# Attention projections as three single-pass products, and scores ahead of the weight transposes

### What is the reference?

```python
x = x + conv_ref(_ln_c(x), ...)            # LayerNorm over the 256 channels
# inside conv_ref, x is (8, 64, 64, 256), 8 heads of 32:
q = x @ Wq.T + bq
k = (x @ Wk.T + bk) * scaling
v = x @ Wv.T + bv
lepe = conv5x5_depthwise(v) + blepe
attn_w = softmax(einsum('bhqnd,bhknd->bhnqk', qr, kr) + mask_w)   # along a row
v1 = einsum('bhnqk,bhknd->bhqnd', attn_w, vr)
attn_h = softmax(einsum('bqwnd,bkwnd->bwnqk', qr, kr) + mask_h)   # along a column
out = (einsum('bwnqk,bkwnd->bqwnd', attn_h, v1) + lepe) @ Wo.T + bo
# then LayerNorm and a feed-forward layer of 8 experts, one for each token
```

### Which lines change?

Wq, Wk and Wv are each held as two float32r tiles: the high half is the float32r copy, and the low half is the raw weight less the high half, both made once at the start by VectorE. The transposed x is held the same way: ScalarE's copy out of PSUM now writes float32r (`xT_high`), and a new VectorE operation, placed between the mask addition and the maxima of a step, writes PSUM less the high half (`xT_low`). Each projection becomes high x high, low weight x high x, and high weight x low x, 12 single-pass matmuls with one accumulation over the bank. The x transposes of a step also wait until the low half of the step before is out. In TensorE's program for the rows stage, the scores of step s now stand ahead of the weight transposes of step s-1. The raw weights are loaded into buffers that the stage uses later (`xn`, `xb_st`), and routing tables not used in the rows stage move to the memory of the columns stage (left out below).

```diff
@@ -234,8 +226,10 @@
                 x_in = sbr("x_in", [P, 2, TT, C])
                 xb_st = sbr("xb_st", [P, 2, TT, C])
                 xn = sbr("xn", [P, 2, TT, C])
-                xnT = sbr("xnT", [P, KC, ST])
-                wq_sb, wk_sb, wv_sb = (sbr(n, [P, KC, C]) for n in ("wq_sb", "wk_sb", "wv_sb"))
+
+                xT_high, xT_low = (sbr(n, [P, KC, ST], F32R) for n in ("xT_high", "xT_low"))
+                wq_hl, wk_hl, wv_hl = ([sbr(f"{n}_{part}", [P, KC, C], F32R) for part in ("high", "low")]
+                                       for n in ("wq", "wk", "wv"))
                 bq_sb = sbr("bq_sb", [P, KC])
                 bk_sb = sbr("bk_sb", [P, KC])
                 bv_sb = sbr("bv_sb", [P, C])
...
@@ -305,7 +307,8 @@
         v_stored = [sem(f"v_stored{n}") for n in range(2)]
         v1_stored = [sem(f"v1_stored{n}") for n in range(2)]
         stat1, eps1, rstd1, xn_ready, xb_ready = (sem(n) for n in ("stat1", "eps1", "rstd1", "xn_ready", "xb_ready"))
-        xT_ready, xnT_done = sem("xT_ready"), sem("xnT_done")
+        xT_ready, xnT_done, xT_low_done = sem("xT_ready"), sem("xnT_done"), sem("xT_low_done")
+        rows_split = sem("rows_split")
         q_ready, k_ready, v_ready = sem("q_ready"), sem("k_ready"), sem("v_ready")
         q_done, k_done, v_done = sem("q_done"), sem("k_done"), sem("v_done")
...
@@ -397,8 +400,9 @@
         @block.sync
         def _(sp):
-            for dst, src in ((wq_sb, wqT), (wk_sb, wkT), (wv_sb, wvT), (wo_sb, woT), (gw_sb, gate_w)):
-                sp.dma_start(dst[:, :, :], src.rearrange("(c p) n -> p c n", p=P)).then_inc(consts, 16)
+            for dst, src in ((xn[:, 0], wqT), (xn[:, 1], wkT), (xb_st[:, 0], wvT), (wo_sb[:, :, :], woT),
+                             (gw_sb[:, :, :], gate_w)):
+                sp.dma_start(dst, src.rearrange("(c p) n -> p c n", p=P)).then_inc(consts, 16)
             for dst, src in ((bq_sb, bq), (bk_sb, bk)):
                 sp.dma_start(dst[:, :], src.rearrange("(c p) -> p c", p=P),
                              allow_slow_non_contiguous=True).then_inc(consts, 16)
...
@@ -642,17 +646,18 @@
                 return last
             def by_rows(s):
-                q = s.plus(-1)
-                if q.valid:
-                    weights_T(q.index, r_ex)
                 if s.valid:
                     need(pe, q_done, s.index + 1)
                     need(pe, k_done, s.index + 1)
                     scores(s.index, r_q[:, s.par], r_k[:, s.par])
+                q = s.plus(-1)
+                if q.valid:
+                    weights_T(q.index, r_ex)
                 q = s.plus(2)
                 if q.valid:
                     need(pe, xn_ready, q.index + 1)
                     need(pe, xnT_done, q.index)
+                    need(pe, xT_low_done, q.index)
                     four_transposes(ps_p[0], xn[:, q.par]).then_inc(xT_ready, 1)
                 q = s.plus(-1)
                 if q.valid:
...
@@ -661,19 +666,26 @@
                 q = s.plus(2)
                 if q.valid:
                     need(pe, xnT_done, q.index + 1)
-                    for bank, wt, taken, ready in ((1, wq_sb, q_done, q_ready), (2, wk_sb, k_done, k_ready)):
+
+                    terms = [(0, xT_high, c) for c in range(KC)] + [(1, xT_high, c) for c in range(KC)] + [
+                        (0, xT_low, c) for c in range(KC)]
+                    for bank, wt, taken, ready in ((1, wq_hl, q_done, q_ready), (2, wk_hl, k_done, k_ready)):
                         need(pe, taken, q.index)
-                        for m in range(KC):
-                            for c in range(KC):
+                        for k, (part, x_, c) in enumerate(terms):
+                            if bank == 1 and k == 2 * KC:
+                                need(pe, xT_low_done, q.index + 1)
+                                settle(pe)
+                            for m in range(KC):
                                 last = nc.tensor.matmul(ps_p[bank][:, ST * m:ST * m + ST],
-                                                        wt[:, c, P * m:P * m + P], xnT[:, c, :],
-                                                        start=(c == 0), stop=(c == KC - 1))
+                                                        wt[part][:, c, P * m:P * m + P], x_[:, c, :],
+                                                        start=(k + m == 0), stop=(k == 3 * KC - 1 and m == 1))
                         last.then_inc(ready, 1)
                     need(pe, v_done, q.index)
-                    for t in range(TT):
-                        for c in range(KC):
-                            last = nc.tensor.matmul(ps_p[3][:, C * t:C * t + C], xnT[:, c, P * t:P * t + P],
-                                                    wv_sb[:, c, :], start=(c == 0), stop=(c == KC - 1))
+                    for k, (part, x_, c) in enumerate(terms):
+                        for t in range(TT):
+                            last = nc.tensor.matmul(ps_p[3][:, C * t:C * t + C], x_[:, c, P * t:P * t + P],
+                                                    wv_hl[part][:, c, :], start=(k + t == 0),
+                                                    stop=(k == 3 * KC - 1 and t == 1))
                     last.then_inc(v_ready, 1)
             looped_steps(pe, 2, 1, by_rows, settle)
...
@@ -851,7 +863,7 @@
                 if q.valid:
                     need(act, xT_ready, q.index + 1)
                     need(act, v_ready, q.index)
-                    nc.scalar.activation(xnT[:, :, :].rearrange("p c t -> p (c t)"), ps_p[0][:, :], ACT.Copy
+                    nc.scalar.activation(xT_high[:, :, :].rearrange("p c t -> p (c t)"), ps_p[0][:, :], ACT.Copy
                                          ).then_inc(xnT_done, 1)
                 q = s.plus(1)
                 if q.valid:
...
@@ -977,6 +989,13 @@
             nc.vector.tensor_scalar(bk_sb[:, :], bk_sb[:, :], SCALING, None, ALU.mult).then_inc(bk_scaled, 1)
             dve.wait_ge(made, 5)
+            for (high, low), raw in ((wq_hl, xn[:, 0]), (wk_hl, xn[:, 1]), (wv_hl, xb_st[:, 0])):
+                nc.vector.tensor_copy(high[:, :, :], raw).then_inc(rows_split, 1)
+            dve.wait_ge(rows_split, 3)
+            for (high, low), raw in ((wq_hl, xn[:, 0]), (wk_hl, xn[:, 1]), (wv_hl, xb_st[:, 0])):
+                nc.vector.tensor_tensor(low[:, :, :], raw, high[:, :, :].bitcast(F32), ALU.subtract
+                                        ).then_inc(rows_split, 1)
+            dve.wait_ge(rows_split, 6)
             dve.wait_ge(r_ready, 5)
             dve.wait_ge(table_cleared, 16 * CLEAR_DMAS)
...
@@ -999,7 +1018,7 @@
                 ins.then_inc(chain, 1)
                 dve.wait_ge(chain, linked())
-            def soft(turn, m, sc, mx):
+            def masked(turn, m, sc):
                 need(dve, s_ready, turn + 1)
                 need(dve, e_ready, turn)
...
@@ -1007,6 +1026,8 @@
                     sc[:, :, :].rearrange("p (a r) k -> p a r k", r=LINES),
                     ps_s[:, :, :].rearrange("p i (c r k) -> p (i c) r k", c=KC, k=64),
                     masks[:, m, :, :].unsqueeze(2).broadcast_to([P, 4, LINES, 64]), ALU.add).then_inc(s_taken, 1)
+
+            def maxima(turn, sc, mx):
                 dve.wait_ge(s_taken, turn + 1)
                 link(nc.vector.tensor_reduce(mx[:, :], sc[:, :, :], AX_X, ALU.max))
                 nc.vector.tensor_scalar(mx[:, :], mx[:, :], -1.0, None, ALU.mult).then_inc(mx_done, 1)
...
@@ -1108,7 +1129,17 @@
                     need(dve, x_load[q.par], 16 * (q.turn + 1))
                     stats(x_in[:, q.par], 0, TT, stat1)
                 if s.valid:
-                    soft(s.index, 0, r_sc, r_max)
+                    masked(s.index, 0, r_sc)
+                q = s.plus(2)
+                if q.valid:
+                    need(dve, xnT_done, q.index + 1)
+                    need(dve, v_ready, q.index)
+                    settle(dve)
+                    nc.vector.tensor_tensor(xT_low[:, :, :].rearrange("p c t -> p (c t)"), ps_p[0][:, :],
+                                            xT_high[:, :, :].rearrange("p c t -> p (c t)").bitcast(F32),
+                                            ALU.subtract).then_inc(xT_low_done, 1)
+                if s.valid:
+                    maxima(s.index, r_sc, r_max)
                 q = s.plus(-1)
                 if q.valid:
                     need(dve, v1_stored[q.par], 32 * q.turn)
...
@@ -1157,7 +1188,8 @@
                     normalised(LAST + q.index, c_rec, o2[:, q.par].rearrange(
                         "p (t r) (d n) -> p t r n d", r=2, n=PARITY))
                 if s.valid:
-                    soft(LAST + s.index, 1, c_sc, c_max)
+                    masked(LAST + s.index, 1, c_sc)
+                    maxima(LAST + s.index, c_sc, c_max)
                 q = s.plus(-4)
                 if q.valid:
                     need(dve, rstd2, q.index + 1)
...
@@ -1391,6 +1423,7 @@
```

(17 more changed lines are left out.)

### Where does the old version spend its time?

One profiled execution on the slowest core, in us unless ns is written; L12 is line 12 of the kernel. 1 busy time (PEld: TensorE's weight loads), 2 busy tenths in 40 slices (PEclk: granted clock), 3 DMA queues, 4 the chain that ended last, 5 costly groups with the idle time before them and its releaser, 6 DMA issues.

```text
span 4782.9 us, 136864 instructions
## 1 busy us (share of the span) xinstructions
PE 4197.8 (88%) x53840; PEld 3759.2 (79%) x53840; DVE 3331.5 (70%) x6277; ACT 2617.9 (55%) x6569; POOL 2172.8 (45%) x2266
## 2 busy tenths in 40 slices
PE   6999999999798858887888782899999999999996
PEld 5878778878687758777777772788888898988996
DVE  5677667767533347888878893677777777777776
ACT  4767667767633247665666661444444454444443
POOL 2222222222100035666767677455555565655665
PEclk9999999999899979888889896899999999999998
DMA  6777767777679986556665553132222313132000
GB/s 177 208 203 206 201 196 203 203 200 208 174 170 296 281 241 206 174 127 181 190 182 146 161 127 108 29 109 78 78 79 75 108 45 115 43 112 103 10 0 1
DMA packets 834038, 687.87 MB, mean 144 GB/s; under 512 B 385464, under 2 KB 790352, under 8 KB 825024
## 3 DMA queue, kind: packets, MB, share of 16 engines
q1 hardware_dynamic: 738656, 510.49, 37.8%
q0 software_dynamic: 60000, 127.81, 7.9%
q10 hardware_dynamic: 34816, 41.95, 3.7%
HBM read 637.40 MB, written 292.67 MB: 194 GB/s over the span
## 4 chain that ended last, share of the span: by engine, by line
PE 59%; DVE 10%; issue 9%; DMA 8%; POOL 6%; ACT 4%; SPq 2%; DVEq 0%; ACTq 0%; POOLq 0%
PE ps_t L808 12%; PE ps_s L791 11%; PE ps_p L668 9%; PE ps_s L608 4%; PE ps_p L675 4%; PE ps_t L620 4%; DMA tok_g<-slot_table,slots_of 3%; PE ps_p L701 3%; PE ps_p L733 3%; PE ps_p L640 2%; ACT r_q L862 2%; POOL slot_table L1374 2%; PE ps_s L701 2%; PE ps_t L701 1%; PE ps_t L632 1%
## 5 line engine op out<-in xcount | busy, mean ns | idle before, releaser
L808 PE MATMUL ps_t<-w2x,h_high 128*128 128x256 f32 x4544 | 848.4, 288 | 29.6 <-DVE h_low L1272 29.6
L808 PEld LDWEIGHTS ps_t<-w2x,h_high 128*128 128x128 f32 x4544 | 720.6, 194 | 42.5 <-DVE h_low L1272 36.2
L808 PE MATMUL ps_t<-w2x,h_low 128*128 128x256 f32 x2272 | 648.0, 285 | 0.0
L950 ACT ACTIVATE h_raw<-ps_s,w1x 128x512 f32<-128x512 f32 x568 | 392.0, 690 | 451.6 <-PE ps_s L791 435.3
L791 PE MATMUL ps_s<-fT_high,w1x 128*128 128x512 f32 x2272 | 619.5, 394 | 7.1 <-DMA w1x<-w_halves,weights_of 3.9
L1272 DVE TENSOR_TENSOR h_low<-h_raw,h_high 128x512 fp32r<-128x512 f32 x568 | 383.1, 687 | 338.5 <-ACT h_high L953 338.5
L831 ACT ACTIVATE c_ex<-c_sc,c_max 128x64 f32<-128x64 f32 x2048 | 502.7, 335 | 74.3 <-DVE c_max L1012 73.8
L831 ACT ACTIVATE r_ex<-r_sc,r_max 128x64 f32<-128x64 f32 x2048 | 502.9, 334 | 43.3 <-DVE r_max L1012 40.6
L791 PEld LDWEIGHTS ps_s<-fT_high,w1x 128*128 128x128 f32 x2272 | 423.2, 189 | 101.6 <-issue 8.4
L1464 POOL DMA_INDIRECT xg<-out,tok_g x300 | 316.6, 1055 | 406.3 <-DVE yo L1260 218.8
L1389 POOL TENSOR_TENSOR xb_st<-x_in,bo_sb 128x512 f32<-128x512 f32 x128 | 164.2, 1283 | 637.9 <-DMA x_in<-in_x 637.9
(11 more groups left out here) (169 smaller groups left out, 9464.6 us busy)
## 6 DMA issues: line engine op xcount, KB each, us to landing
band<-in_bands ACTq DMA_DIRECT2D x128, 320.0 KB, 5.5
v_rows<-v_st SPq DMA_DIRECT2D x256, 132.0 KB, 2.9
v_in<-v_rows SPq DMA_DIRECT2D x128, 264.0 KB
x_in<-in_x SPq DMA_DIRECT2D x128, 256.0 KB, 4.1
xb_rows<-xb_st SPq DMA_DIRECT2D x256, 128.0 KB, 3.5
q_cols<-r_q SPq DMA_DIRECT2D x128, 256.0 KB, 3.0
k_cols<-r_k SPq DMA_DIRECT2D x128, 256.0 KB, 3.6
lepe_rows<-big SPq DMA_DIRECT2D x64, 512.0 KB, 9.4
```

What stands on the lines that cost most here:

```text
L808: last = nc.tensor.matmul(ps_t[:, C * i:C * i + C], x_[:, f, rows], w2_hl[par][w_][:, f, :], start=(k == 0), stop=(k == 3 * FB - 1))
L950: nc.scalar.activation(h_raw[:, f, :], ps_s[:, f % 2, :], ACT.Relu, bias=b1_sb[par][:, f:f + 1]).then_inc(relu_done, 1)
```

### How long did it take before?

| What | Value |
|---|---|
| Median of 3 runs | 4798.8 us (4786.32 to 4800.93) |
| Profiled execution: its own time, its span | 4784.58 us, 4782.9 us |
| Share of the span busy: PE, PEld, DVE, ACT, POOL | 88%, 79%, 70%, 55%, 45% |
| Granted TensorE clock at 240 to 600, 600 to 1000, 1000 to 1400 us | 0.99, 0.97, 0.96 |
| Period of a step in the rows stage near 800 us (from one score group, 808.59, to the next, 818.07) | 9.48 us |
| On the chain in such a step: weight transposes (L620), scores (L608), x transposes (L640) | 0.87, 1.09, 0.60 us |
| From the start of the weight transposes (807.55) to ScalarE's copy of them (808.63) | 1.08 us |
| 16 exponentials of a step (L831) | 3.92 us |
| VectorE: mask (L1006), maxima (L1011), their negation (L1012), reciprocal (L1018) | 1.23, 1.22, 0.17, 0.26 us |
| VectorE: LayerNorm applied (L1043, two), statistics (L1035, two), aggregates (L1038, two) | 1.70, 0.74, 0.25 us |
| VectorE, every second step: weight split (L1136, L1137), mean of one | 0.42, 0.73 us |

### What happened to the run time?

The kernel now needs 1.0% more time.

| | before | after |
|---|---|---|
| Median | 4792.6 us (4781.8 to 4800.9) | 4842.0 us (4835.1 to 4844.7) |
| Profiled execution, span | 4782.9 us | 4841.6 us |
| Ratio | | 1.0103, 95% interval 1.0089 to 1.0118 |

What follows compares the result with a forecast made beforehand. TensorE's chain was taken to bound the rows step. A period of 9.25 us for 9.48 saves 29 us, lower-clock stretches 5 to 8 more, the weight split costs about 3.5: 4768 us, range 4725 to 4810.

Steps and rivals of the forecast that it cites:

- That TensorE sets the old period, and gets time back: Rows stage: TensorE's chain sets the 9.48 us period; single-pass projections take 4.3 us instead of 5.5, giving back 1.2 us.
- That most of it is lost to VectorE's low half: Rows step: VectorE's low half, about 0.7 us, delays maxima, normalisation and v eviction; period near 9.25 us, 29 us saved.
- That only clean steps count: Rows stage: all 128 steps reckoned at the clean steps' 9.48 us spacing, saving 0.23 x 128 = 29 us.
- That scores first help, since the last exponentials finish behind them: Rows step: scores ahead of the weight transposes let the last exponentials finish behind them, 1.1 us.
- That only the rows stage changes: Whole kernel: only the rows stage's 128 steps change, apart from about 3.5 us for the weight split at the start.
- The way to slower it named: Rows stage: VectorE, 8.6 us a step, with expert-weight split misses its slack; period 9.7 us, 4825 us; slower 0.13.

### Why was the prediction wrong?

The forecast was 4768 us, 31 us below the 4798.8 us known then; the measured time is 4842 us, 49 more than before. The main cause is the low half of x, which the change has VectorE make on the chain that sets a step of the rows stage: with that one operation left out (and a result that is less exact) the kernel takes 4762.6 us, 79 less than the change and 0.6% less than before. So it costs all that the single-pass products give, and more.

The second cause is where TensorE's hardware loops lie in its code. The change made TensorE's program longer, and behind each of the five back-edges (jumps to the loop's top) of the columns loop a second stall appeared, 15.7 us together; in the rows loop, which stalled twice already, the back-edges cost 7.8 us more. Together that is 23.5 of the 58.7 us between the two traces, if the 7.8 are of the same kind, which no run shows by itself. With 80 idle instructions ahead of the loops and the whole change in place the second stall is gone in both loops, and 4842.0 us become 4806.8. These 35 us are more than the change lost by position, since the kernel before had the second stall in its rows loop: there the moved kernel takes 67.6 us, against 84.9 after the change and 77.1 before.

**That TensorE sets the old period, and gets time back.** Right in kind. It forecast 36 products at 0.12 us, 4.3 us for 5.5. With the low half left out they took 4.55 us on the chain in place of 5.42: 0.87 us back and not 1.2.

**That most of it is lost to VectorE's low half.** Right, and the chain was the right one: high half, low half, maxima, normalisation, v eviction, v products, scores. Its sum was not. From the start of the weight transposes it forecast the high half at 2.6 us, the low half done at 3.35, the v eviction at 6.6, the scores at 8.1 and a period of 9.25. Measured in a clean step (transposes at 810.84): 2.64, 3.57, 6.88, 8.55 and 9.64. The high half ends at 813.48 and the low half starts only at 813.72; the forecast set this handover to nothing, and it is most of what is late at the v eviction. The v products, from 817.78 to the scores at 819.39, take 1.6 us and not 1.4. These two terms are the 0.4 us. A saving of 0.23 us a step became a loss of 0.16 against the clean 9.48. This is the step of the forecast that cost most: it had the rows stage 29 us faster, and it became 24.6 us slower.

Half of the miss in the clean period, 0.20 of 0.39 us, belongs to the hardware loop. In the first and the last image, whose steps are written out, the clean step after the change is 9.44 us, 0.20 shorter than inside the loop, and before it was 9.48 in both places. The handover to the low half is 0.17 us there and 0.24 in the loop, and the reciprocal starts 0.08 us after the start of the negation and not 0.22. In the loop the counts that an engine waits for are computed with the loop's register, outside they are constants; that this is what makes the difference is likely and was not tried.

**That only clean steps count.** The forecast took the old clean step for the old step. In the loop the mean was 9.59 before and is 9.84 after, +22.5 us over 90 steps. VectorE's small negation of the maxima takes 0.9 us in place of 0.17 where it falls beside GpSimd's addition on x, in 14 of those steps before and 30 after. Before, the step behind such a one made up for part of it: 13 of 14 took 9.05 or 9.06 us, against a mean of 9.44 without. After, with VectorE on the cycle, there is less to make up with: they took 9.45 to 9.54, against 9.59. Steps with a long negation are on average 0.77 us longer than the others after the change, 30 x 0.77 = 23 us; before they were 1.01 us longer, 14 x 1.01 = 14 us. So the collision can account for 9 of the 22.5 us, and the steps without one (9.59 against 9.44) for the other 13. That the collision makes those steps long is argued from the traces, not shown: another form of the negation was held up in the same way and took the same 4840 us, and no run took the collision away and kept the rest.

**That scores first help, since the last exponentials finish behind them.** Wrong by itself. The scores used to fill the time in which ScalarE copies the transposed weights and x. Ahead of the transposes they leave it empty: the order alone, with float32 projections, makes the kernel 4835.1 us, 42 slower, with a step of 10.0 us. With the split in place it is the better order, by 13 us (the old one took 4854.6), because the maxima are late behind the low half and the exponentials wait for them; with the old order the weight transposes come right behind the v products and wait for those exponentials (0.33 us in the step read), with the new one the scores fill that time.

**That only the rows stage changes.** Wrong, and the second step that failed: the rest of the program became 34 us slower in the traces, 27.8 of them in the columns stage. In the trace after, TensorE stalls for 3.73 us behind the columns loop's back-edge and again for 1.63 us 28 passes later; before it stalled once. The five such steps cost 74.5 us and not 58.8 in the columns stage, and 84.9 and not 77.1 in the rows. The same second stall, and 75.0 us, came when the kernel before had nothing but 180 idle instructions put ahead of its columns loop. The transfers that bring TensorE's code number 365 before, 385 after, and 375 with the 80 idle instructions: ten back-edges, ten transfers less. That the stall is the wait for such a transfer is inferred from this and from the position; no view names what TensorE waits for.

**The way to slower it named.** VectorE, with the expert-weight split on every second step, would miss its slack: a period of 9.7 us and 4825 us. It had the engine and nearly the period (9.64 clean, 9.84 in the mean), and at 13% far too small a chance, but not the reason. VectorE is not short of time: in the step shown it sits idle for 1.42 us until the high half is there. And the steps in which it splits expert weights are the shorter ones, 9.57 us against 10.15; all 30 long negations lie in the others.

Open are some 14 us that stay between the moved kernel (4806.8) and the one before. In their traces, the 90 steps of the rows loop are 13.6 us longer together (9.75 against 9.59 each), which the shorter back-edges there nearly cancel. What is left of the difference lies behind the rows stage: 4.1 us more up to the columns stage (397.0 against 392.9) and 8.6 in its first image (155.7 against 147.1). There TensorE waits for one transfer of v for 31.3 to 32.7 us in all five kernels with split projections, the moved one too, and for 25.4 to 26.0 us in the three without. So the longer wait comes with the changed kernel, and not with the code's position or TensorE's order; whether the moved tables, the moved buffers or the transfers of that stretch make it was not tried.

### What carries over to other kernels?

A cheaper product that needs one more operand moves its price to the engine that makes the operand: sum that engine's chain with its handovers (0.24 us for the largest here, and 0.17 for the same one outside the hardware loop), and compare it with the mean step and not with the cleanest one. An order of work that looks idle-free on one engine may be the cover for another's copies; look at what runs beside a block before moving it. And when a change adds instructions to an engine with hardware loops, read the first step behind each back-edge, also in stages that were not touched, before crediting the difference to the change: 80 idle instructions that move the loops' tops made the kernel 35 us faster here. They have to stand where the engine waits anyway: these took 12 us within TensorE's 28 us wait at the start, while 180 of them, 0.15 us each, outlasted a wait of 11.4 us by 15.9. The kernel before stalls twice in its rows loop too, so padding alone may make it faster; that was not tried.

### What did the runs show of the hardware?

Code comes to TensorE by transfers of 6.31 MB / 385 = 16.4 KB each, and a taken back-edge of the columns loop cost a stall of 3.5 to 4.3 us before the first pass in the rows shown, with a second one of 1.6 to 2.1 us, 27 or 28 passes later, that came with 180 idle instructions and went with 80. "Runtime: NRT & Kernel Launch" of the Trainium skill (Instruction fetch mechanics) says that code is refilled in blocks of 16 KiB, and that a taken branch whose target is not held forces a fetch of the target's page before execution can go on; this case's traces agree, in the size and in the stall. It says that a sequential crossing is mostly hidden. That holds in the steady steps (transfers started at 811.5 and 819.3 us after the change, and TensorE's products and scores around them show no such stall), but not for the first crossing behind a back-edge: there TensorE stood still for the 1.6 to 2.1 us.

The granted clock falls in these steps. In the back-edge step of the rows loop at 515 us, with 2.88 and 2.15 us of stalls, it was 0.67 of full speed after the change, and 1.00 with the code moved and one stall of 2.76 us; full is 2.4 GHz, and the lower level is 1.2 GHz. The weight transposes behind the second stall took 1.97 us, and 1.09 in a clean step. This step is the widest of five: their means are 0.77 after, 0.87 with the code moved and 0.85 before, where TensorE also stalled twice. So a stall less did not bring the full clock back in general.

```profile
514.90:531.90 17.00, 11.24 (x169) 10.12 (x168) 7.54 (x15) 6.93 (x24) 3.48 (x4) 0.67 0.51 140
```

```profile
509.30:522.00 12.70, 8.75 (x179) 7.98 (x179) 7.95 (x15) 7.05 (x23) 3.53 (x4) 1.00 0.64 173
```

These are the windows of that step after, and with the code moved: length, then busy time of PE, PEld, DVE, ACT and POOL with their instructions, granted clock, share of the DMA engines, GB/s.

A VectorE operation on 16 elements a partition took 0.9 us on average beside GpSimd's 1.3 us addition and 0.17 alone, with a scalar operand and with two tensors alike. "Advanced Engine Details and Errata" of the Trainium skill (GPSIMD Details) says that GpSimd shares a read and a write interface with VectorE and conflicts with its instructions in a two-port mode or with two SBUF inputs; the run with the two-tensor form agrees with the second, 33 of 128 held up. The form with a scalar operand has one input and was held up as well, 35 of 128; whether it ran in a two-port mode no view shows.
